# Loading x earlier, moving its layer-norm statistics to VectorE, and keeping TensorE busy while an adjacency matrix is built

**Trace summary.** How to read it: one execution, slowest core, us unless ns; L and a number is a source line. 1 busy time by engine, 2 the same in 40 slices (tenths; PEclk the granted TensorE clock), 3 DMA queues, 4 the chain that set the end, 5 groups by cost and what they waited for, 6 DMA issues and landing times. The chain is left out here.

```text
span 960.9 us, 20931 instructions
## 1 busy us (share of the span) xinstructions
PE 767.5 (80%) x8224; PEld 701.6 (73%) x8224; DVE 654.5 (68%) x1492; ACT 474.9 (49%) x946; POOL 32.9 (3%) x30
## 2 busy tenths in 40 slices
PE   3777889859975977998997399988774999883498
PEld 2555666639974977998997298887663888873498
DVE  5887999973336555334446789998386999876732
ACT  1899989850012012112113488987345988851200
POOL 1000000000002000000000000000030000005000
PEclk8897999979987997999997589999856999996699
DMA  2200000008930000000002000000001599839101
GB/s 72 62 10 11 9 5 2 1 12 312 415 142 1 2 1 1 2 1 1 2 1 103 31 16 15 19 2 1 5 1 31 119 191 197 174 57 248 28 22 31
DMA packets 95541, 56.58 MB, mean 59 GB/s; under 512 B 88216, under 2 KB 89674, under 8 KB 95048
## 3 DMA queue, kind: packets, MB, share of 16 engines
q1 hardware_dynamic: 94238, 53.04, 20.1%
q10 hardware_dynamic: 1194, 2.06, 0.7%
HBM read 9.65 MB, written 24.97 MB: 36 GB/s over the span
## 5 line engine op out<-in xcount | busy, mean ns | idle before, releaser
L598 PE MATMUL banks<-y_sb,adjacency 128*128 128x192 f16 (+1 forms) x2500 | 226.1, 251 | 30.3 <-DVE y_sb L637 30.3
L598 PEld LDWEIGHTS banks<-y_sb,adjacency 128*128 128x128 f16 x2500 | 219.1, 100 | 31.8 <-DVE y_sb L637 30.8
L428 PE MATMUL counts<-hot_code,hot_row 128*128 128x100 f16 (+3 forms) x1568 | 123.4, 222 | 35.4 <-ACT hot_code L521 18.3
L428 PEld LDWEIGHTS counts<-hot_code,hot_row 128*128 128x128 f16 x1568 | 96.6, 103 | 74.2 <-DVE hot_code L338 29.5
L1638 PE MATMUL banks<-loose,y_sb 128*128 128x194 f16 x540 | 100.2, 250 | 0.0
L1637 PE MATMUL banks<-x_sb,gat_masks 128*128 128x194 f16 x420 | 78.8, 251 | 25.8 <-DVE gat_masks L1566 16.0
L338 DVE TENSOR_TENSOR hot_code<-codes_iota,unpacked 128x600 f16<-128x600 f16 x196 | 96.8, 554 | 0.0
L620 DVE TENSOR_REDUCE h_sb<-banks 128x96 f32<-128x192 f32 x75 | 26.7, 356 | 102.3 <-PE banks L598 65.3
L535 ACT ACTIVATE adjacency<-counts 128x800 f16<-128x800 f32 x98 | 81.1, 827 | 10.4 <-PE counts L428 10.4
L1637 PE MATMUL banks<-x_sb,y_sb 128*128 128x194 f16 x400 | 74.9, 249 | 12.6 <-DVE h_sb L1566 8.7
L1610 ACT ACTIVATE gat_masks<-y_sb,node_scalars 128x640 bf16<-128x640 f32 x84 | 68.1, 825 | 29.8 <-PE banks L1638 17.9
(11 more groups left out here) (225 smaller groups left out, 1315.3 us busy)
## 6 DMA issues: line engine op xcount, KB each, us to landing
kept_adj<-adjacency SPq DMA_DIRECT2D x5, 4000.0 KB, 32.1
y_sb<-a_dst_rows SPq DMA_DIRECT2D x10, 320.0 KB, 3.4
window_keys<-edge_keys SPq DMA_DIRECT2D x184, 5.0 KB
kept_x<-x_sb SPq DMA_DIRECT2D x1, 1200.0 KB, 4.3
residual<-h_sb SPq DMA_DIRECT2D x5, 240.0 KB, 2.2
loose<-residual SPq DMA_DIRECT2D x1, 1200.0 KB, 9.7
x_sb<-kept_x SPq DMA_DIRECT2D x1, 1200.0 KB, 12.1
out_x<-x_sb SPq DMA_DIRECT2D x4, 240.0 KB
```

The lines of the kernel that those rows point to most:

```text
L428: last = nc.tensor.matmul(counts[:, 2 * (p % HELD) + i, start:end], hot_row[:, q % 2, b * QUAD + w, :], hot_codes(q % 2, b)[:, w, start - ...
L598: return nc.tensor.matmul(k.ps[:, j % G, 0:cols], k.ADJ[:, i, j * P:(j + 1) * P], k.Y[:, i, 0:cols], start=i == 0, stop=i == NT - 1)
```

**Starting point.**

| what | value |
|---|---|
| median of 3 executions | 964.14 us (964.03 to 964.93) |
| the profiled execution | 962.88 us, span 960.9 us |
| TensorE busy | 767.5 us, 80% of the span |
| VectorE busy | 654.5 us, 68% |
| ScalarE busy | 474.9 us, 49% |
| moved by DMA | 56.58 MB, mean 59 GB/s |

**Computes.**

```python
h = jnp.maximum(_layernorm(x, axis=-1), 0.0)      # mean and variance of every row of x
x = x + _L0_gnn_ref(h, src, dst, ...)             # two graph convolutions with a batch norm between
h = jnp.maximum(_layernorm(x, axis=-1), 0.0)
x = x + _L1_gnn_ref(h, src, dst, ...)             # two mean aggregations
h = jnp.maximum(_layernorm(x, axis=-1), 0.0)
x = x + _L2_gnn_ref(h, edge_index, ...)           # two attention layers with graph norms
h = jnp.maximum(_layernorm(x, axis=-1), 0.0)
x = x + _L3_gnn_ref(h, edge_index, 3125)          # a normalised sum over the sources
...
def _layernorm(x, axis=-1, eps=1e-05):
    m = jnp.mean(x, axis=axis, keepdims=True)
    v = jnp.var(x, axis=axis, keepdims=True)
    return (x - m) / jnp.sqrt(v + eps)
```

**Change tried.** x is loaded by SyncE in six transfers ahead of the stores of the codes, where ScalarE loaded it in two after the first window loads. VectorE takes its statistics with `bn_stats`, five tiles ahead of the addresses and twenty after them, and a few small operations at the end of the build join the two halves of each row; ScalarE's statistics are gone. TensorE runs 60 products of a constant tile ahead of the sample counts and 45 behind them, into a bank that is not read. Up to twelve addresses instead of four are read into registers at once, and of the first two loads ScalarE issues four windows each instead of half.

```diff
+ADDRESSES = 12
+BY_ACT = 4
+STATS_FIRST = 5
+BUSY_FIRST, BUSY_NEXT = 60, 45
...
-    for at in range(0, len(windows), QUAD):
-        some = windows[at:at + QUAD]
+    for at in range(0, len(windows), ADDRESSES):
+        some = windows[at:at + ADDRESSES]
...
+        sp.wait_ge(x_pad, 1)
+        for g in range(NG):
+            full = min((g + 1) * G, NT - 1)
+            sp.dma_start(k.X[:, g * G:full, :], d.x[g * G * P:full * P, :].rearrange("(t p) f -> p t f", p=P)).then_inc(x_in, 16)
+        sp.dma_start(k.X[0:LAST, NT - 1, :], d.x[(NT - 1) * P:N, :]).then_inc(x_in, 16)
         sp.wait_ge(codes_ready, 1)
...
-                         windows[:len(windows) // 2] if load < 2 else windows, window_in[load])
+                         windows[:len(windows) - BY_ACT] if load < 2 else windows, window_in[load])
...
-        dve.wait_ge(count_ready, 1)
-        dve.tensor_scalar(k.start_i[:, :], count_ps, float(STEP), None, ALU.mult).then_inc(starts_ready, 1)
+        dve.wait_ge(x_in, 16 * (NG + 1))
+        for t in range(NT):
+            if t == STATS_FIRST:
+                dve.wait_ge(count_ready, 1)
+                dve.tensor_scalar(k.start_i[:, :], count_ps, float(STEP), None, ALU.mult).then_inc(starts_ready, 1)
+            last = dve.bn_stats(node_stats[:, t, :], k.X[:, t, :])
+        last.then_inc(stats_ready, 1)
...
-        dve.wait_ge(squares_ready, 1)
+        dve.wait_ge(stats_ready, 1)
+        half_mean, half_sum = ([node_stats[:, :, 3 * e + n] for e in range(2)] for n in (1, 2))
+        chain.later(dve.tensor_tensor(k.mean0[:, :], half_mean[0], half_mean[1], ALU.add))
+        chain.later(dve.tensor_tensor(part_sum[:, :], half_mean[0], half_mean[1], ALU.subtract))
+        chain(dve.tensor_tensor(k.var0[:, :], half_sum[0], half_sum[1], ALU.add))
+        chain.later(dve.tensor_scalar(k.mean0[:, :], k.mean0[:, :], 0.5, None, ALU.mult))
+        chain(nc.vector.scalar_tensor_tensor(out=part_sum[:, :], in0=part_sum[:, :], scalar=C / 4, in1=part_sum[:, :],
+                                             op0=ALU.mult, op1=ALU.mult))
+        chain(dve.tensor_tensor(k.var0[:, :], k.var0[:, :], part_sum[:, :], ALU.add))
...
+        def keep_busy(times):
+
+            for _ in range(times):
+                nc.tensor.matmul(keys_ps[:, 0:NW], bound[:, 0:P], bound[:, :], start=True, stop=True)
+
+        pe.wait_ge(iotas, 1)
+        keep_busy(BUSY_FIRST)
         for s in range(SLICES):
...
         last.then_inc(count_ready, 1)
+        keep_busy(BUSY_NEXT)
...
-        act.wait_ge(x_pad, 1)
-        act.dma_start(k.X[:, 0:NT - 1, :], d.x[0:(NT - 1) * P, :].rearrange("(t p) f -> p t f", p=P)).then_inc(x_in, 16)
-        act.dma_start(k.X[0:LAST, NT - 1, :], d.x[(NT - 1) * P:N, :]).then_inc(x_in, 16)
+            load_windows(nc, k, d, act, mybir.EngineType.Activation, load, window_keys,
+                         range(FIRST[load + 1] - BY_ACT, FIRST[load + 1]), window_in[load])
...
-            if 0 <= t < NT:
-                chain(nc.scalar.activation(centred, k.X[:, t, :], ACT.Copy, scale=1.0 / C, accum_out=k.mean0[:, t:t + 1]))
-                nc.scalar.activation(squared, k.X[:, t, :], ACT.Square, scale=-1.0, bias=k.mean0[:, t:t + 1],
-                                     accum_out=k.var0[:, t:t + 1]).then_inc(mean_ready, 1)
```

More of the change, by code:

```diff
@@ L164, in build_adjacency @@
     distance = sb("distance", [P, 2, QUAD, WIDE[-1]], F16)
+    node_stats = sb("node_stats", [P, NT, 6], F32)
+    part_sum = sb("part_sum", [P, NT], F32)
     zeros = sb("zeros", [P, P], F16)
@@ L178, in build_adjacency @@
     pads = k.ADJ[0:1, 7 + SLICES, 0:4 * (LEAD + WE)].bitcast(F32).rearrange("p (e n) -> p e n", e=2)
-    centred = k.ADJ[:, 0, NW * W - 4 * C:NW * W - 2 * C].bitcast(F32)
-    squared = k.ADJ[:, 0, NW * W - 2 * C:NW * W].bitcast(F32)
     counts = c.enter_context(nc.psum_tensor("counts", [P, 2 * HELD, 512], F32))
@@ L195, in build_adjacency @@
     distance_ready, act_hot_ready = sem("distance_ready"), sem("act_hot_ready")
-    mean_ready, squares_ready = sem("mean_ready"), sem("squares_ready")
+    stats_ready = sem("stats_ready")
     degree_ready, out_deg_ready, total_ready, flag_ready = (
         sem("degree_ready"), sem("out_deg_ready"), sem("total_ready"), sem("flag_ready"))
-    dve_chain, pool_chain, act_chain = sem("dve_chain1"), sem("pool_chain1"), sem("act_chain1")
+    dve_chain, pool_chain = sem("dve_chain1"), sem("pool_chain1")
     g_keys_in, g_hot_ready, g_counted, g_window_done, g_stored, g_degree_ready = (
@@ L248, in _ @@
             load_windows(nc, k, d, sp, mybir.EngineType.SP, load, window_keys,
-                         windows[:len(windows) // 2] if load < 2 else windows, window_in[load])
-        sp.wait_ge(x_in, 32)
+                         windows[:len(windows) - BY_ACT] if load < 2 else windows, window_in[load])
+        sp.wait_ge(x_in, 16 * (NG + 1))
         sp.wait_ge(flag_ready, 1)
@@ L495, in _ @@
         for load in range(2):
-            windows = range(FIRST[load], FIRST[load + 1])
-            load_windows(nc, k, d, act, mybir.EngineType.Activation, load, window_keys, windows[len(windows) // 2:], window_in[load])
-        act.wait_ge(x_pad, 1)
-        act.dma_start(k.X[:, 0:NT - 1, :], d.x[0:(NT - 1) * P, :].rearrange("(t p) f -> p t f", p=P)).then_inc(x_in, 16)
-        act.dma_start(k.X[0:LAST, NT - 1, :], d.x[(NT - 1) * P:N, :]).then_inc(x_in, 16)
+            load_windows(nc, k, d, act, mybir.EngineType.Activation, load, window_keys,
+                         range(FIRST[load + 1] - BY_ACT, FIRST[load + 1]), window_in[load])
         def counts_of(window, n):
@@ L522, in one_hot @@
                                  bias=1.0).then_inc(act_hot_ready, 1)
-        chain = Chain(act, act_chain)
         of = [load for load in range(len(LOADS)) for q in quads(load)]
@@ L536, in _ @@
                                  counts_of(2 * (p % HELD), 2), ACT.Copy, scale=UNIT).then_inc(stored, 1)
-            t = p - 8
-            if t == 0:
-                act.wait_ge(x_in, 32)
-            if 0 <= t < NT:
-                chain(nc.scalar.activation(centred, k.X[:, t, :], ACT.Copy, scale=1.0 / C, accum_out=k.mean0[:, t:t + 1]))
-                nc.scalar.activation(squared, k.X[:, t, :], ACT.Square, scale=-1.0, bias=k.mean0[:, t:t + 1],
-                                     accum_out=k.var0[:, t:t + 1]).then_inc(mean_ready, 1)
-        act.wait_ge(mean_ready, NT)
-        act.sem_inc(squares_ready, 1)
         act.wait_ge(stored, PAIRS)
```

**Predicted.** The prediction took the build, a chain on VectorE, as the bound, with the layers following it. From 964.1 us it took 8.9 us for the dense stretch and 2.2 us for the start, giving 953 us, range 947 to 958.

**Outcome.** Faster: a run takes 1.5% less time than it did.

The changed kernel takes 949.28 us (median of 4 executions, 947.9 to 950.89) against 964.12 us before, timed beside it (4 executions, 964.03 to 964.93): a ratio of 0.9845, with an interval of 0.9828 to 0.9862. That is 14.8 us less. The prediction was 953 us in a range of 947 to 958.

A forecast was written before the change was run, and what follows sets the result against it.

The forecast's parts named there:

- The main cause: Build, 42.48 to 100 us: VectorE waits for products that wait for ScalarE, which also runs 50 statistics operations, 16.2 us.
- estimated at 0.2: Twenty `bn_stats` behind the addresses: 0.2 us each, under the 0.35 us of a row of 196, fitting the first-window wait.
- The small operations that join the halves: End of the build: the small joining operations fit into VectorE's wait for the degrees.
- The gain of the dense stretch: Build, 42.48 to 100 us: VectorE busy only 48.60 of 57.52 us; the whole 8.9 us counted as won.
- The start: Ahead of 42.48 us: earlier addresses and loads win about 2 us, 2.2 in the sum, however early the first quads become.
- the third load of windows: Start of the build: SyncE issues this load, turned only at 40.27 us, so earlier addresses need not bring all forward more.
- The addresses: Start of the build: with TensorE kept busy before the counts, addresses come some 1.8 us earlier than 14.75 us.
- the cancelling: SyncE's window loads at the start: four more windows to issue and fewer address gaps, taken to cancel.
- early quads would not count beyond the load: Start of the build: this part wins about 2 us, however early the first quads become.
- The strongest way to slower: Early x delays keys and addresses some 5 us; added products lower TensorE's clock, VectorE waits again: 968 us; slower 0.04.
- The busy products: Ahead of the sample counts (5.39 us, lower clock): TensorE kept busy should follow VectorE's comparisons; addresses some 1.8 us earlier.

**Why the prediction was right, and where it was short.**

**The main cause was named and is shown.** The prediction was that ScalarE, with 50 statistics operations among its copies and one-hot matrices, held up TensorE's products, and these held up VectorE, which sets the length of the build. In the kernel before, the waits from 42 to 125 us say so (engine, line and what it waited for: us in total, times, longest):

```profile
PE counts L428 <- ACT hot_code L521: 14.0, 13, 2.0
DVE hot_row L331 <- PE counts L428: 7.3, 5, 2.2
DVE unpacked L317 <- PE keys_ps L412: 1.4, 1, 1.4
```

And so do the engines from 60 to 80 us, in the kernel before and then in the changed one (from:to, length; busy and count of TensorE's products, TensorE's weight loads, VectorE, ScalarE and GpSimd; granted clock, transfers):

```profile
60.00:80.00 20.00, 12.72 (x153) 10.29 (x150) 16.49 (x27) 19.71 (x68) 0.00 (x0) 0.83 0.05 11
60.00:80.00 20.00, 17.56 (x214) 13.04 (x212) 19.97 (x33) 17.71 (x41) 0.00 (x0) 0.91 0.05 12
```

Put back on ScalarE in the otherwise changed kernel, the statistics brought it from 949.28 to 962.64 us; taken out of the kernel before, and nothing else, they brought it from 963.98 to 954.55 us. VectorE's busy time in the 57.52 us between 42.48 and 100 us is 47.67 and 48.60 us with them and 57.45 us without, in both surroundings. So moving the statistics is worth 9.4 us by itself, and 13.4 of the 14.8 us are lost when it alone is undone.

**Why so cheap on VectorE.** On ScalarE a tile took two operations of 270 and 375 ns and two reads of a sum of 190 and 187 ns, 25.7 us for 25 tiles (6.8 + 9.4 + 4.8 + 4.7), in a stretch where it was busy 19.7 of 20 us. The reads, from 42.5 to 125 us of the kernel before (count, busy us, mean ns, idle before):

```profile
L541 ACT ACTIVATION_READ_ACCUMULATOR adjacency<-x_sb 128x1 f32 x25 | 4.8, 190 | 0.0
L542 ACT ACTIVATION_READ_ACCUMULATOR adjacency<-x_sb,mean 128x1 f32 x25 | 4.7, 187 | 0.0
```

VectorE took the 25 tiles in 0.90 + 3.27 = 4.17 us, 0.17 us each (estimated at 0.2): twenty within a wait for the first keys that had been 4.67 us, five within a wait for the counts that had been 2.82 us. The small operations that join the halves end at 189.88 us, and VectorE then still waits for the degrees until 192.02, so they cost nothing, as was said.

**The gain of the dense stretch was put a little low.** The prediction counted the 8.9 us of idle time between 42.48 us, where VectorE begins the sixth quad of windows (a quad is four), and 100 us. From the sixth quad to the first layer the time fell from 208.10 - 42.48 = 165.62 us to 194.98 - 39.40 = 155.58 us, by 10.0 us. Idle time of VectorE is 8.9 of it; 0.9 us is busy time, 150.09 us before from the sixth quad to the last one-hot matrix against 149.19 after for the same work, and the last 0.3 us lies behind the one-hot matrices. That operations which follow each other without a wait overlap at their seams would explain the busy time, but this was not tested.

**The start was put a little low as well, and what had held it before was read wrong.** The prediction counted 2.2 us for it. It took the third load of windows, which SyncE issues and TensorE turned at 40.27 us, for what limits the start, and the four more windows that SyncE has to issue to cancel against its fewer gaps for addresses. The addresses were said to come 1.8 us earlier and came 1.74 us earlier, and the cancelling nearly held: up to the end of the third load SyncE took 22.46 us for 40 windows before and 22.12 us for 44 after, and ended 2.07 us earlier (36.30 for 38.37 us). But the sixth quad began 3.08 us earlier, because before it had not waited for that load. In the kernel before (start, duration, engine, line and operation, idle time before it):

```profile
26.66 1.18 ACT L513 ACTIVATE distance<-codes_iota,negative 128x100 f16<-128x100 f16 x4 [3.93 <-issue]
28.46 1.83 PE L428 MATMUL counts<-hot_code,hot_row 128*128 128x100 f16 x18 [4.27 <-ACT hot_code L521]
41.55 0.44 DVE L317 CAST unpacked<-keys_ps 128x280 f16<-128x280 f32 x1
```

ScalarE issued windows and x until 26.55 us and only then wrote its first codes. The products waited 4.27 us for these, the third quad began at 31.67 us, and from there VectorE was busy 10.78 of 10.81 us until the sixth at 42.48 us; it unpacked the third load on the way without a wait. In the changed kernel ScalarE issues eight windows in place of twelve and no x, and begins its codes at 18.70 us; the third quad began 5.9 us earlier (25.76 us), and now the load is the last to come, so that 3.08 us of this is left. That early quads would not count beyond the load was right for the changed kernel. That the two limits lay close together before (TensorE turned the load 1.28 us before VectorE came to it), so that the term came out near its measured size, was luck.

**Twelve addresses at a time are worth 2.4 us of this.** With four at a time in the otherwise changed kernel, SyncE took 24.54 us for the 44 windows, the sixth quad came 2.41 us later, and the kernel took 951.85 us. Twelve addresses cost a gap of 1.21 us at once, four cost 0.79 us, which is 0.10 us a window in place of 0.20. Reading the addresses into registers took 0.56 us for four and 1.0 us for twelve. The Trainium skill, "DMA: Bandwidth & Descriptors", section "Latency and other measured facts", gives a floor of about 600 ns for `tensor_load` and says that the compiler unrolls it fourfold by default to spread that; the trace comes near the floor with 0.56 us for four, and shows that groups of twelve spread it further.

**The strongest way to slower did not come.** The prediction had named two dangers. x ahead of the stores of the codes held up neither the addresses nor the first windows (14.18 for 15.91 us). And the clock was not lower than before where products are dense: from 42.48 to 100 us the granted clock was 0.95 for 0.85, and VectorE waited for nothing.

**The busy products were right in kind, and what they are worth varies.** The 32 counts took 5.39 us before, 168 ns a product of 196 columns, which is the lower of the two levels, 1.2 GHz; behind 60 busy products they took 3.50 us. The level is read from the products and not from the row of the granted clock, which says 1.00 for this stretch in either kernel: a single one stands in the trace with 322 to 373 ns before and with 245 to 248 ns after. In the changed kernel without the busy products the counts took 4.48 us, and among them are products of 373 as well as of 245 ns, so the clock rose while they ran; the addresses came 0.87 us later, where 1.8 us had been counted for these products. In the kernel before without the statistics, which has no busy products either, the counts took 5.08 us. The Trainium skill, "TensorE: Matmul & The Clock Gate", section "Part 1: The HAM clock gate (the "warmup" mystery)", has products start one after another at N / 1.2 GHz when cold and at N / 2.4 GHz and about 2.5 ns when warm, an estimate of 163 and 84 ns for 196 columns; the trace agrees with 168 ns for the counts of before, and with 3.96 us / 45 = 88 ns for the 45 products behind the counts.

**What stays open.** Without the busy products the changed kernel took 952.70 us, 3.4 us more, and only 0.8 us of it lies in the build; what is left comes from the layers behind, where in the profiled execution the granted clock rose later and the first sum came 1.2 us later. With the busy products kept and the first layer as late (ten tiles of statistics ahead of the addresses) it took 950.46 us, and the kernel before has none and was not slow in these layers. The cause stays open. The parts also don't add up: the statistics alone are worth 9.4 us and all else alone 1.3 us, against 14.8 us together. Of the 4.1 us between, 1.7 lie in the build: the first layer began 10.27 and 1.11 us earlier with the parts alone and 13.12 us earlier with both. About 2 us more lie behind it, where the kernel before without the statistics took 755.0 us in its profiled execution and the kernel before 752.8. In the run with the statistics on ScalarE its first statistics operation began 1.1 us earlier than before (41.8 for 42.91 us) and the first layer 1.1 us (206.99 for 208.10 us), although the sixth quad was 2.1 us earlier: an earlier start is worth there only what ScalarE can follow.

**What to carry to other kernels.**

Where two engines run at nearly the same pace, side work on the one that seems to have room can stop the other: look for an engine that is busy 19.7 of 20 us in the stretch that waits, not at its share of the span (49% here), and check in the waits that it is the one waited for. Being full alone does not show it: from 100 to 120 us of the kernel before, ScalarE was busy 19.76 of 20 us and VectorE 19.97. Place such work where another engine waits at the start anyway, and have its input there by then. When a start is made earlier, follow it to the next thing that it waits for (here a queue of small transfers) and count only what is left there; and look whether the thing that you take for the limit was waited for at all before.

**What the runs showed of the hardware that was not expected.**

- Sums that ScalarE gives out beside an activation cost an operation of their own, 187 to 190 ns each beside 270 and 375 ns of work. One `bn_stats` of 128 x 96 values on VectorE stands in the group as 234 ns and follows the one before after 0.16 us (3.27 us / 20).
- The 60 busy products did not keep the clock up in every execution. In the changed kernel they ended 0.71 us ahead of the counts, which took 3.50 us. With the statistics back on ScalarE and with ten tiles ahead, TensorE sat idle 1.70 and 1.56 us between them, the clock fell in the middle of the counts, and they took 4.54 us; with four addresses it had sat idle 1.50 us and the counts took 3.50 us. The counts of the run with the statistics back on ScalarE, and the windows of TensorE around the fall (from:to, length, busy and count, clock, transfers):

```profile
9.63 4.54 PE L417 MATMUL degree_ps<-adjacency,ones_h 125*1 125x196 f16 x32 [1.70 <-DVE adjacency L315]
```

```profile
10.00:12.00 2.00, 1.96 (x18) 0.79 0.76 267
12.00:14.00 2.00, 2.00 (x14) 0.50 0.05 18
```

- The layers behind the build, which no edit touched, took from 752.2 to 755.9 us in the profiled executions. That spread of 3.7 us is more than the whole early start is worth at the sixth quad (3.08 us).
